# A graph network's block loop: VectorE takes a round's first chunk at the block's head, and the feed-forward's first half goes ahead of the sums

**Profiler page.** The page is one execution under the profiler, slowest core; times in us unless marked ns, Lnnn a source line. Parts: engine busy times, 40 slices in busy tenths (PEclk is TensorE's granted clock), DMA queues, the critical chain, the costliest instruction groups (busy, mean ns, idle before and its releaser), DMA issues. The chain is left out here.

```text
span 4809.2 us, 99362 instructions
## 1 busy us (share of the span) xinstructions
PE 3640.0 (76%) x17128; PEld 2689.3 (56%) x17129; DVE 3577.1 (74%) x5494; ACT 1886.9 (39%) x4155; POOL 3083.1 (64%) x2969
## 2 busy tenths in 40 slices
PE   8874448888899999278888999995667666666666
PEld 6432236666676676256666767774445555544544
DVE  6732267777788885577888888873799988888866
ACT  3442213344444455033434454553333333334343
POOL 0052167777777773577777777763677777677653
PEclk9886768999999999688999999997766677766766
DMA  3452556776677673567766776653566555555442
GB/s 122 159 164 70 141 161 201 223 215 207 210 231 218 206 221 123 157 212 219 221 208 204 238 232 219 215 180 101 159 178 194 179 169 177 174 168 161 144 141 70
DMA packets 384186, 864.68 MB, mean 180 GB/s; under 512 B 160913, under 2 KB 173671, under 8 KB 384118
## 3 DMA queue, kind: packets, MB, share of 16 engines
q0 software_dynamic: 232080, 680.08, 47.6%
q1 hardware_dynamic: 151720, 183.05, 11.4%
q10 hardware_dynamic: 318, 0.84, 0.0%
HBM read 791.89 MB, written 143.30 MB: 194 GB/s over the span
## 5 line engine op out<-in xcount | busy, mean ns | idle before, releaser
L1243 POOL DMA_INDIRECT kv<-kv_dram,idx x2616 | 2733.0, 1045 | 990.0 <-issue 721.1
L1792 PE MATMUL ps_acc<-kv,ident 128*128 x5232 | 1353.3, 424 | 56.4 <-DVE kv L1411 42.9
L1792 PEld LDWEIGHTS ps_acc<-kv,ident 128*128 128x128 f32 x5232 | 1115.9, 216 | 321.4 <-issue 141.5
L1307 DVE TENSOR_TENSOR kv<-kv,ps_q 128x1024 f32 x654 | 786.4, 1215 | 304.9 <-DMA kv<-kv_dram,idx 247.0
L1312 DVE TENSOR_REDUCE sc<-kv 128x32 f32 (+2 forms) x654 | 784.1, 1211 | 15.3 <-DVE kv L1307 13.1
L1411 DVE TENSOR_TENSOR kv<-kv,ps_q x654 | 753.4, 1215 | 3.2 <-DVE sm L1534 3.2
L1620 ACT COPY agg<-ps_acc 128x256 f32<-128x256 f32 x147 | 54.7, 372 | 1449.0 <-issue 742.2
L1786 PE MATMUL ps_acc<-acc_scaled,ident 128*128 128x256 f32 x306 | 145.6, 571 | 423.8 <-DVE acc_scaled L1375 423.8
L1843 PE MATMUL ps_big<-xnaT,w_ffn 128*128 128x128 f32 x3136 | 374.1, 278 | 2.8 <-ACT xnaT L1683 2.8
L1843 PEld LDWEIGHTS ps_big<-xnaT,w_ffn 128*128 128x128 f32 x3136 | 357.9, 192 | 14.6 <-issue 3.3
L1856 PE MATMUL ps_w<-w_ffn,shared 128*128 128x256 f32 x1568 | 364.6, 386 | 0.0
(11 more groups left out here) (215 smaller groups left out, 4800.2 us busy)
## 6 DMA issues: line engine op xcount, KB each, us to landing
rec_dram<-rec_out SPq DMA_DIRECT2D x98, 512.0 KB, 4.2
rec_in<-rec_dram SPq DMA_DIRECT2D x98, 512.0 KB, 4.8
kv<-kv_dram,idx POOLq DMA_INDIRECT x2616, 3.6
rec_by_node<-rec_in SPq DMA_DIRECT2D x49, 512.0 KB, 2.8
windows<-kv SPq DMA_DIRECT2D x49, 384.0 KB, 2.4
kv_dram<-rec_in SPq DMA_DIRECT2D x49, 256.0 KB, 2.1
rec_out<-in_x SPq DMA_DIRECT2D x48, 128.0 KB
w_ffn<-in_L_gnn_w SPq DMA_DIRECT2D x4, 1024.0 KB, 6.4
```

The costliest lines, as they stand in the source:

```text
L1243: pool.indirect_dma_start(kv[:, u * W + slot, :], None, kv_dram[l], bass.IndirectOffsetOnAxis(ap=idx[:, u, slot:slot + 1], axis=0), bounds ...
L1307: nc.vector.tensor_tensor(at, at, q, ALU.mult).then_inc(s["mul"], 1)
L1792: mm = nc.tensor.matmul(ps_acc[:, 0:D], ident[:], at[:, :, slot, :].rearrange("p a d -> p (a d)"), start=False, stop=False, skip_group_che ...
```

**Timings so far.**

| | before |
|---|---|
| time, median of 3 runs | 4815.64 us (4813.87 to 4816.09) |
| time of the profiled execution | 4810.93 us |
| its span | 4809.2 us |
| TensorE matmuls busy | 3640.0 us (76%) |
| VectorE busy | 3577.1 us (74%) |
| GpSimd busy | 3083.1 us (64%) |
| ScalarE busy | 1886.9 us (39%) |
| the gathers of key and value rows (L1243), x2616 | 2733.0 us busy, 990.0 us idle before them |
| DMA | 864.68 MB, mean 180 GB/s |
| granted TensorE clock, mean | 0.831 of full speed |

**Computes.**

```python
def _L0_gnn_ref(x, edge_index, ...):              # two layers, 8 heads of 32, feed-forward of 1024
    h = x @ w_in + b_in
    for l in range(L):
        xn = _layernorm(h, ln1_g[l], ln1_b[l])
        q, k, v = (xn @ w[l] + b[l] for each of wq, wk, wv)       # (n, H, DH)
        scores = jnp.einsum('ehd,ehd->eh', q[dst], k[src]) * scale
        m = jax.ops.segment_max(scores, dst, num_segments=n)
        ex = jnp.exp(scores - m[dst])
        attn = ex / jax.ops.segment_sum(ex, dst, num_segments=n)[dst]
        agg = jax.ops.segment_sum(attn[:, :, None] * v[src], dst, num_segments=n)
        h = h + agg.reshape(n, TD) @ wo[l] + bo[l]
        xn2 = _layernorm(h, ln2_g[l], ln2_b[l])
        h = h + jax.nn.gelu(xn2 @ w1[l] + b1[l], approximate=False) @ w2[l] + b2[l]
    return h

def _L1_gnn_ref(node_features, ...):              # one layer, 4 heads of 64, a relation row added to each key
    ...
    mod_k = K[src] + 0.2 * rel_w[edge_relations][:, None, :]
    ...                                           # the same softmax and sums; no feed-forward
    return _layernorm(msgs.reshape(N, H * D) @ Wo + bo + node_features) * gamma + beta

h = jnp.maximum(_layernorm(x), 0.0)
x = x + _L0_gnn_ref(h, edge_index, ...)
h = jnp.maximum(_layernorm(x), 0.0)
x = x + _L1_gnn_ref(h, edge_index, edge_type_64, ...)
```

**Modification.** On VectorE, the wait for a round's first chunk, and the increment of "taken" that follows it, move from inside `scores` to the head of the block, ahead of `start`; for a further round of the same block they come behind `weigh`. On TensorE, `feed_forward` (the first product of the feed-forward, L1835) moves from the head of iteration b, where it ran for block b-2, to just ahead of `sums` in the iteration before, where it runs for block b-1; `feed_out` (the second product) moves to the head of the iteration, ahead of `turn_sums`. On ScalarE, the gelus (`hidden`) move along, from behind `take_sums` to the end of the iteration before.

```diff
--- before.py
+++ after.py
@@ -1281,6 +1281,10 @@
 
                         return chunks[:, one((k % 2) * CPS + c), :, z * D:(z + 1) * D].rearrange("p a s d -> p (a s) d")
 
+                    def landed(c):
+                        landings[c].wait()
+                        dve.sem_inc(s["taken"], 1)
+
                     def scores(b, k, chunk0, filled, meanwhile=lambda: None):
 
                         q = ps_query.unsqueeze(1).broadcast_to([P, CH, D])
@@ -1289,10 +1293,6 @@
                         if typed:
                             dve.wait_ge(s["relrow"], GROUPS * (k + 1))
                             settle(dve)
-
-                        def landed(c):
-                            landings[c].wait()
-                            dve.sem_inc(s["taken"], 1)
 
                         def add_relation(c):
                             at = chunk_of(k, c, 0).rearrange("p s (h d) -> p s h d", h=H)
@@ -1317,7 +1317,8 @@
 
 
                         def next_chunk(c):
-                            landed(c)
+                            if c:
+                                landed(c)
                             if typed:
                                 if c:
                                     products(c - 1)
@@ -1522,6 +1523,7 @@
                             if exists(b - 2):
                                 second(b - 2)
                         if exists(b):
+                            landed(0)
                             counts = blocks.next(b)
                             k, chunk0, filled = last_round(counts)
                             start(b)
@@ -1728,8 +1731,6 @@
                     def iteration(b):
                         if exists(b - 1):
                             take_sums(act.snap(blocks.rounds, min_val=1))
-                        if exists(b - 2) and not typed:
-                            hidden(b - 2)
                         if exists(b):
                             counts = blocks.next(b)
                             k, chunk0, filled = last_round(counts)
@@ -1770,6 +1771,8 @@
                             feed_forward(b - 1)
                         if exists(b - 2) and not typed:
                             turn_normed(b - 2)
+                        if exists(b - 1) and not typed:
+                            hidden(b - 1)
                         if exists(b):
                             free_unused(k, filled)
 
@@ -1875,11 +1878,9 @@
 
                     def iteration(b):
                         if exists(b - 2) and not typed:
-                            feed_forward(b - 2)
+                            feed_out(b - 2)
                         if exists(b - 1):
                             turn_sums(b - 1)
-                        if exists(b - 2) and not typed:
-                            feed_out(b - 2)
                         if exists(b - 3) and not typed:
                             pe.wait_ge(s["xTs2"], b - 2)
                             settle(pe)
@@ -1904,6 +1905,8 @@
                             turn_hidden(b - 1)
                         if exists(b - 2) and not typed:
                             turn_normed(b - 2)
+                        if exists(b - 1) and not typed:
+                            feed_forward(b - 1)
                         if exists(b):
                             sums(k, chunk0, filled)
```

**Predicted.** GpSimd's gathers were taken to bound the untyped layers (1206 us, 96% of the stretch). Terms: -7 (taken) -6 (drains) +8 (loop) = -5 us, giving 4811 us, between 4793 and 4829; within 0.2% at 0.60.

**Outcome.** Run time went up by 0.78%.

The kernel became slower: 4852.07 us (median of 8 runs, 4845.18 to 4855.74) against 4813.86 us (8 runs, 4808.59 to 4816.09) beside it. The ratio is 1.0078, with a 95% interval of 1.0067 to 1.0089. The profiled execution took 4849.74 us.

What follows compares the result with a forecast made beforehand.

Steps and rivals of the forecast that it cites:

- the price of the loop: TensorE's loop in blocks of three chunks or fewer: 0.5 us slower each, some 20 blocks, entered as +8 us.
- The open copy: TensorE, between second product and projection: the copy of aggT comes to stand there, about 0.8 us with its signals.
- The wait for the gelus: TensorE, before the second product: a wait of 0.36 us (1509.78 to 1510.14) goes.
- Four-chunk blocks: Untyped layers: a four-chunk block costs GpSimd about 18 x 1.30 = 23.4 us, more than VectorE's or TensorE's turn.
- The gain from the early "taken": GpSimd's waits for "taken": freed about 1 us earlier by taking chunk 0 before the start operations; entered as -7 us.
- The gain from the drains: End of each untyped layer: the drain loses a product and gelus, about 3 us twice, entered as -6 us.
- The named way to slower: Sums ending 4 us later hold chunks back; GpSimd's used-chunk waits grow 0.5 us in most of 98 blocks; near 4850 us.
- The typed layer: VectorE leads there, busy 1166 us, gathers take 1266 of 1400 us; only one wait moves a little.

**Why the prediction was wrong.**

The prediction was 4811 us, between 4793 and 4829, with no measurable change as the likeliest case. The time was 4852.07 us, 0.78% slower.

**The cause of the loss.** In the three-chunk blocks TensorE's turn sets the pace, and with the change it does so in the second layer's four-chunk blocks too. The new order puts a wait into that turn. The first product now runs between the transposes of the hidden rows and the sums, so it starts when ScalarE has copied the turned rows (xnaT), and ScalarE did three copies of another block's record before that. TensorE idled 137.7 us ahead of that product where it was 2.8: 1.19 us a turn in the first layer's smaller blocks and 1.74 in the second's, where ScalarE has one more copy in this place. In the second layer the granted clock fell in about half of the blocks of three and four chunks and the product took up to 5.44 us instead of 3.82. With the copy of xnaT put before the record, and nothing else changed, the kernel took 4816.81 us, as before the change (ratio 1.0001, 0.9991 to 1.001). With six products of weights put into the wait, which leaves the copy where it is, the product took 3.81 us in all three- and four-chunk blocks and the kernel 4834.27 us. So the clock is worth about 18 of the 38 us, and the rest is the wait and the order itself. The earlier copy removed nearly all of both; 0.36 us a turn stayed in the first layer's three-chunk blocks (20.25 us against 19.89) and 0.23 in the second's.

**The step that failed: the price of the loop, 0.5 us in each block of three chunks or fewer, 8 us in all.** The place was right in the main (23 of the 38 us were lost in the three-chunk blocks), and the term was mis-sized because it lacked two parts, the wait for xnaT and the slower clock behind it. It reckoned a wait for the gelus that goes (0.36 us) against the copy of the turned sums (aggT) that comes to stand open (0.8 us), and it took the start of the first product behind the transposes as free. From the transposes to the sums of the chunks a turn of the first layer went from 1.94 to 6.20 us, 0.45 us more than the product's own 3.81; in the second layer it went from 1.93 to 7.57, 1.8 us more than the 3.82 at full clock. The period rose by 1.06 us in the first layer and 1.82 us in the second. ScalarE's order, record before xnaT, was in the code, and the timeline before showed xnaT ready only 1.5 us after the transposes; nothing waited for it then.

The two parts that the term did have came out so. The open copy was sized well: the stretch behind the second product grew from 4.77 to 5.52 us in the first layer (from 5.32 to 5.53 in the second). The wait for the gelus was misread. Before the change no block's second product waited for them; in the 0.36 us between the two products TensorE finished the transposes of the sums and did a product with the biases:

```profile
1509.62 0.38 PE L474 MATMUL ps_t<-ident,agg 128*128 128x128 f32 x2
1509.93 0.28 PE L479 MATMUL ps_w<-bias_parts,ones_rows 3*128 3x256 bf16 x1
```

From the sums to the second product only 0.07 us went beyond the first product itself (4.03 to 0.14 us, less 3.82).

**Four-chunk blocks.** GpSimd's 18 transfers at 1.30 us, 23.4 us, were said to be above TensorE's turn, so that these blocks could lose nothing. Before the change they were above it, with a period of 23.48 us against a turn of TensorE of 22.2 in the second layer. The change lengthened that turn to 23.2 us, still 0.2 below, and to about 24.8 in the seven blocks of 18 where the first product ran slow; the period went to 23.97 us, 9 us in all. With the six products of weights in the wait it was back at 23.46. In blocks of five and six chunks the claim held (29.90 and 29.91 us).

**The gain from the early "taken" (VectorE's count of chunks that have landed), 7 us.** It isn't there: with VectorE's earlier wait for the first chunk alone the kernel took 4815.22 us against 4816.6 (ratio 0.9996, 0.9987 to 1.0006). GpSimd's waits did shrink to their fixed gaps, as was forecast; that this would shorten the kernel was the error.

**The gain from the drains, 3 us twice.** None came. From the first layer's last block to the second layer's first gather (of a record) the path grew by 3.9 us, from 70.3 to 74.2, and from the second layer's last block to the typed layer's first gather by 0.4. That taking the product out of one iteration only put it into another fits this, but no run tests it. With xnaT copied first the 4 us of the first layer's end were gone.

**The named way to slower, near 4850 us.** The time is what it gave, by luck: the route is not. It had GpSimd held up by chunks that the sums free later, in most of 98 blocks. GpSimd's waits for used chunks (those whose place it may gather into only when the sums are done with them) did grow, from 38.8 us over 35 to 81.2 over 76 in the untyped layers, but in the second layer's last blocks VectorE never waited for a gather; it waited 23.3 us for the second product, where it was 9.3. And with xnaT copied first those waits were still 66.5 us over 65, at the time of before.

**The typed layer** did not change measurably, as predicted: 38.8 us are lost at the end of the span, and 39.3 were lost at the last untyped block.

The Trainium skill, in "TensorE: Matmul & The Clock Gate", Part 1, says that the array's clock is gated by how busy the engine has been of late and has two levels only. The trace agrees as far as it goes: the granted clock was 1.00 with TensorE busy 0.94 of 2.70 us, 0.69 in the 5.50 us behind that, and 1.00 in the dense sums that followed; its clock records hold full and half speed alone.

**What to carry to other kernels.**

Before work moves up in an engine's order, look for who makes its input, and at what stands ahead of that in the maker's own order: a copy that nobody waited for becomes the head of the path, and two independent steps swapped on ScalarE took the kernel from 4852.07 to 4816.81 us here. Before a gap between two operations is counted as a wait, look at what else the engine does in it. Work out the turn of each engine for each size of block, not for the mean: TensorE's longer turn was hidden under GpSimd's 29.9 us in the large blocks, just hidden or just not in four-chunk ones (23.2 or 24.8 us against 23.5), and paid in full in three-chunk ones. Where matmuls move behind a wait, price them at the clock that they may find there, not at the one that they had behind dense work.

**What the runs showed that was not expected.**

- A wait of TensorE can cost about as much again in what runs behind it. In the second layer's three-chunk blocks, with a wait of 1.74 us ahead of it, the first product took 5.44 us in four of eight and 3.81 in the others; in the first layer's, with 1.19 us, always 3.81. Six products without use (1.50 us) in that wait brought it to 3.81 us in all of them, and the kernel down by 18 us. The length of this one wait doesn't decide it: in the first layer's four-chunk blocks, at the same 1.19 us, four of 18 were slow, and with xnaT copied first, at 0.89 us, four of 18 of the second layer's. Which turns are hit stays open.
- The slow stretch had been there before the change in the larger blocks, in the sums: their matmuls took 426 to 431 ns on average in the first twenty blocks of five and six chunks and 379 after. The first product took it over, 5.7 us on average instead of 3.82. GpSimd sets the period there, which stayed at 29.9 us, so it costs nothing; the same slow product in the second layer's smaller blocks was paid for.
- With xnaT copied first, the kernel is no faster than before the change although TensorE idles less for the normalized hidden rows (xna; 168.9 us from 600 to 3290 us, where it was 204.8 to 3250 us): the four-chunk blocks and the larger ones stay on GpSimd's pace, 23.5 and 29.9 us, and the three-chunk blocks keep the open copy of aggT (47.4 us over 98).
